# Loading a head's weights in three transfers instead of two

## The edit

The load of the mid and queries weights is split: one transfer (288 KB) for what the mid matmuls read, one (256 KB) for what the queries matmuls read, each with its own semaphore. Each is issued again when its own matmuls are done, and SyncE's order becomes mid, out, queries, store of b, store of a (every second head). The queries matmuls now wait for their own load. Besides, semaphores that live over two stages are taken from the object that runs the stages and are cleared at the end of the kernel.

```diff
+        wq_loaded = [sem(f"w_wq_loaded{s}") for s in range(2)]
...
+            def head_columns(k, a, b):
+                return d["head_weights"][k // 2][:, (k % 2) * HEAD_WIDTH + a:(k % 2) * HEAD_WIDTH + b]
+
             def load_mid(k):
-                sp.dma_start(mid_weights[:, k % 2, :], d["head_weights"][k // 2][:, (k % 2) * HEAD_WIDTH:(k % 2) * HEAD_WIDTH + MID_WIDTH]).then_inc(mid_loaded[k % 2], 16)
+                sp.dma_start(mid_weights[:, k % 2, :QC * (P + R)], head_columns(k, 0, QC * (P + R))).then_inc(mid_loaded[k % 2], 16)
+
+            def load_queries(k):
+                sp.dma_start(mid_weights[:, k % 2, QC * (P + R):], head_columns(k, QC * (P + R), MID_WIDTH)).then_inc(wq_loaded[k % 2], 16)
...
             for k in range(2):
                 load_mid(k)
                 load_out(k)
+                load_queries(k)
             clear_stale(sp)
             for k in range(H):
                 if k + 2 < H:
+                    sp.wait_ge(mid_mm, k + 1)
+                    load_mid(k + 2)
                     sp.wait_ge(b_mm, k + 1)
                     load_out(k + 2)
                     sp.wait_ge(a_mm, k + 1)
-                    load_mid(k + 2)
+                    load_queries(k + 2)
                 sp.wait_ge(b_lo, k + 1)
...
             def head_queries(k):
+                pe.wait_ge(wq_loaded[k % 2], 16 * (k // 2 + 1))
                 pe.wait_ge(mid_done, k + 1)
...
-                clear(sp, self.used)
+                clear(sp, self.used + self.shared)
         self.held.close()
+        self.lasting.close()
```

More of the change, by code:

```diff
@@ L467, in load_scales @@
                 sp.dma_start(scale_rows[:], scale_dram.rearrange("(o c) p -> o (c p)", o=1).broadcast_to([P, (N + KC) * P])).then_inc(rows_loaded, 16)
+            def head_columns(k, a, b):
+                return d["head_weights"][k // 2][:, (k % 2) * HEAD_WIDTH + a:(k % 2) * HEAD_WIDTH + b]
             def load_mid(k):
-                sp.dma_start(mid_weights[:, k % 2, :], d["head_weights"][k // 2][:, (k % 2) * HEAD_WIDTH:(k % 2) * HEAD_WIDTH + MID_WIDTH]).then_inc(mid_loaded[k % 2], 16)
+                sp.dma_start(mid_weights[:, k % 2, :QC * (P + R)], head_columns(k, 0, QC * (P + R))).then_inc(mid_loaded[k % 2], 16)
+            def load_queries(k):
+                sp.dma_start(mid_weights[:, k % 2, QC * (P + R):], head_columns(k, QC * (P + R), MID_WIDTH)).then_inc(wq_loaded[k % 2], 16)
             def load_out(k):
-                sp.dma_start(out_weights[:, k % 2, :], d["head_weights"][k // 2][:, (k % 2) * HEAD_WIDTH + MID_WIDTH:(k % 2 + 1) * HEAD_WIDTH]).then_inc(out_loaded[k % 2], 16)
+                sp.dma_start(out_weights[:, k % 2, :], head_columns(k, MID_WIDTH, HEAD_WIDTH)).then_inc(out_loaded[k % 2], 16)
             for k in range(2):
@@ L1884, in __init__, with sem @@
         self.nc, self.held, self.used = nc, ExitStack(), []
+        self.lasting, self.shared = ExitStack(), []
+    def sem(self, name):
+        self.shared.append(self.lasting.enter_context(self.nc.semaphore(name)))
+        return self.shared[-1]
     def run(self, build, *args):
@@ L1923, in program @@
             with ExitStack() as first:
-                sb1, _, sem1 = ring(first, nc)
+                sb1, _, _ = ring(first, nc)
                 tok = {"sum": sb1("tok_sum", [P, NT]), "neg_mean": sb1("tok_negmean", [P, NT]), "sq": sb1("tok_sq", [P, NT])}
@@ L1934, in program @@
                     with ExitStack() as loads:
-                        sb_in, _, sem_in = ring(loads, nc)
-                        w_in = weight_buffers(sb_in, sem_in)
+                        sb_in, _, _ = ring(loads, nc)
+                        w_in = weight_buffers(sb_in, stages.sem)
                         stages.run(stage_masked_attention, d, x_res, mean, rstd, ident, tok, w_in)
@@ L1944, in program @@
                         stages.run(stage_quantize, d, scr, x_res, rstd, tok, w_guT, w_dT, scale_rows, ident_b, qT, out_scale, w_in)
-                    h_in = head_buffers(sb1, sem1)
+                    h_in = head_buffers(sb1, stages.sem)
                     stages.run(stage_quantized_gated, d, x_res, w_guT, w_dT, scale_rows, ident_b, qT, out_scale,
```

## The computation

```python
# second layer: rows divided by their scale and rounded to FP8
w_scale = jnp.max(jnp.abs(Wr), axis=1, keepdims=True) / FP8_MAX
qw = _fp8(Wr / w_scale)

# third layer, for each of H = 16 heads
q_hk = (hidden_q @ Wq.T).reshape(b, s, H, K)
q_big = jnp.einsum('bshk,hkq->bshq', q_hk, w_kc_q)
q_r = jnp.einsum('bshq,hqr->bhsr', q_big, W_qr)
...
ctx_lat = jnp.einsum('bhsd,hkd->bshk', ctx_c, w_kc_kv)
out = ctx_lat.reshape(b, s, H * K) @ Wo.T
```

## Where the time went without the edit

| | |
|---|---|
| time, median of 3 runs | 1329.84 us (1327.7 to 1333.19) |
| time of the profiled execution | 1329.3 us |
| span of its profile | 1327.5 us |
| busy over the span | PE 85%, weight loads 64%, DVE 73%, ACT 53%, POOL 32% |
| mid matmuls of the first and of the last head start at | 72.2 and 193.7 us |
| load of a head's mid and queries weights, issue to landing | 544 KB, median 4.3 us (3.8 to 5.7) |
| load of a head's out weights | 320 KB, median 4.3 us |
| store of b, of a head | 512 KB, median 5.3 us |

### Its profile

How to read it: one execution, slowest core, us unless ns; L and a number is a source line. 1 busy time by engine, 2 the same in 40 slices (tenths; PEclk the granted TensorE clock), 3 DMA queues, 4 the chain that set the end, 5 groups by cost and what they waited for, 6 DMA issues and landing times. The chain is left out here.

```text
span 1327.5 us, 18857 instructions
## 1 busy us (share of the span) xinstructions
PE 1126.8 (85%) x5605; PEld 845.5 (64%) x5605; DVE 964.4 (73%) x1911; ACT 704.2 (53%) x1402; POOL 420.2 (32%) x390
## 2 busy tenths in 40 slices
PE   5556677988733589999999999999999999959998
PEld 1134553444222467888888888888888887737887
DVE  5888757999874267777777777777777777538886
ACT  4786675666522256656565655555556555412211
POOL 3541002454460143434333333333434333200000
PEclk9966768999775689999999999999999999979999
DMA  8555672000059955243442353332534331051001
GB/s 288 155 177 187 202 249 90 1 32 33 32 158 301 314 196 167 67 131 108 113 125 80 77 156 96 121 99 71 162 87 115 103 84 33 1 207 50 32 32 48
DMA packets 78971, 158.58 MB, mean 119 GB/s; under 512 B 9133, under 2 KB 37575, under 8 KB 78663
## 3 DMA queue, kind: packets, MB, share of 16 engines
q1 hardware_dynamic: 77159, 152.17, 37.6%
q0 software_dynamic: 1760, 5.77, 1.5%
HBM read 85.55 MB, written 38.81 MB: 94 GB/s over the span
## 5 line engine op out<-in xcount | busy, mean ns | idle before, releaser
L1316 POOL TENSOR_TENSOR l_prob<-l_prob,l_rinv 128x512 f32<-128x512 f32 x256 | 266.3, 1040 | 482.5 <-DVE l_rinv L1481 482.5
L1440 ACT ACTIVATE l_pT<-l_psp 128x512 fp32r<-128x512 f32 x256 | 153.3, 599 | 241.5 <-PE l_psp L1358 241.4
L1371 PE MATMUL l_psc<-l_pT,l_kv 128*128 128x512 f32 x768 | 242.4, 424 | 0.0
L1489 DVE TENSOR_REDUCE l_nmax<-l_pss 128x1 f32<-128x512 f32 x256 | 174.8, 683 | 64.2 <-PE l_pss L1351 59.9
L1493 DVE TENSOR_TENSOR l_pT<-l_psp,l_pT 128x512 fp32r<-128x512 f32 x256 | 176.5, 689 | 59.3 <-ACT l_pT L1440 58.7
L1388 PE MATMUL l_pso<-l_outw,l_cT 128*128 (+1 forms) x768 | 207.6, 394 | 3.1 <-DVE l_acc L1506 3.1
L1445 ACT ACTIVATE l_prob<-l_pss,l_nmax 128x512 f32<-128x512 f32 x256 | 175.3, 685 | 46.7 <-DVE l_nmax L1489 41.0
L1388 PEld LDWEIGHTS l_pso<-l_outw,l_cT 128*128 128x128 f32 x768 | 143.8, 188 | 38.1 <-DVE l_acc L1506 4.8
L1358 PE MATMUL l_psp<-ident,l_prob 128*128 128x128 f32 x1024 | 157.4, 276 | 10.4 <-POOL l_prob L1316 10.2
L1351 PE MATMUL l_pss<-l_kst,l_qst 128*128 128x512 f32 x512 | 161.6, 397 | 2.4 <-DMA l_kst<-l_kpair 1.2
L1358 PEld LDWEIGHTS l_psp<-ident,l_prob 128*128 128x128 f32 x1024 | 125.3, 141 | 56.0 <-POOL l_prob L1316 27.8
(11 more groups left out here) (196 smaller groups left out, 1766.3 us busy)
## 6 DMA issues: line engine op xcount, KB each, us to landing
l_kst<-l_kpair SPq DMA_DIRECT2D x128, 256.0 KB, 4.4
l_aw<-s_a SPq DMA_DIRECT2D x32, 512.0 KB, 3.3
w_midweights<-in_head_weights SPq DMA_DIRECT2D x16, 544.0 KB, 4.3
s_b<-w_bparts SPq DMA_DIRECT2D x16, 512.0 KB, 5.3
s_xT<-p_xT SPq DMA_DIRECT2D x16, 512.0 KB, 5.9
l_xT<-s_xT SPq DMA_DIRECT2D x16, 512.0 KB, 7.2
l_outw<-s_b SPq DMA_DIRECT2D x16, 512.0 KB, 7.3
w_outweights<-in_head_weights SPq DMA_DIRECT2D x16, 320.0 KB, 4.3
```

What stands on the lines that cost most here:

```text
L1316: pool.tensor_tensor(prob[:, j % 4, :], prob[:, j % 4, :], rinv[:, j % 4:j % 4 + 1].broadcast_to([P, S]), ALU.mult).then_inc(normed, 1)
L1371: ins = pe.matmul(ps_c[:, slot, :], kv[:, x, c, :], pT[:, slot, y, c, :], start=(c == 0 and m == 0), stop=(c == TPB - 1 and m == 2))
L1440: act.activation(pT[:, (at // 4) % 2, 0, :, (at % 4) * P:(at % 4 + 1) * P], ps_p[:, at % 2, :].rearrange("p (c n) -> p c n", n=P), ACT.Cop ...
L1489: dve.tensor_reduce(nmax[:, j % 4:j % 4 + 1], ps_s[:, j % 2, :], AX_X, ALU.max, negate=True).then_inc(max_done, 1)
```

## Forecast, written ahead of the run

ACT's 20.7 us of idle time from 130 to 205 us was taken to bound the gain; DVE's 6 us maximum and the hand-overs keep half, leaving about 10 us of gain: 1320 us predicted, range 1311 to 1328.

## On the chip

Change in run time: -1.5%.

The changed kernel takes 1310.53 us (median of 4, 1308.58 to 1314.55), the kernel before on the same chip 1330.66 us (median of 4): a ratio of 0.9849, 95% interval 0.9822 to 0.9875, or some 20 us less. The prediction had the direction and half of the size (1320 us, range 1311 to 1328).

The account below looks back on a forecast made before the run.

Parts of the forecast that it names:

- little could be won before 130 us: Quantizing stage, 90 to 130 us: DVE is busy 37.2 of 40 us, so little can be gained there.
- where no engine was full: Quantizing stage, 130 to 205 us: DVE busy 48.1 of 75 us, ACT 54.3, PE 49.8; the gain comes here.
- 22 of PE's 29.7 us of waiting for mid weights: Quantizing stage: PE loses some 22 of the 29.7 us it waits, in 12 waits, for a head's first weights.
- how many items earlier each load would be issued: Quantizing stage loads: odd heads get four or five items of lead instead of two or three; even ones keep about two.
- the store of a would still hold back the loads of even heads: Queue's program order: for every second head the transfer still comes after the a store, leaving about two items of lead.
- ACT's idle time from 130 to 205 us: Second half of the quantizing stage: ACT is idle 20.7 of 75 us, which bounds the gain.
- the 6 us maximum on DVE: Quantizing stage: DVE's 6 us maximum, together with the hand-overs, keeps half of ACT's 20.7 us; about 10 us are gained.
- the hand-overs between engines: Quantizing stage: passing work between engines, together with DVE's 6 us maximum, keeps half of ACT's 20.7 us of idle time.
- The other side: Quantizing stage: DVE and ACT set the rhythm, or a store holds even heads; about 1327 us; within 0.5% 0.29.

## Afterwards

### Why the prediction was half right

**Main cause.** The kernel before had a closed loop in its quantizing stage: the load of a head's weights waited for the queries matmuls of the head that had used the slot, and in PE's program order these stood behind the mid matmuls of the following head, which themselves waited for the load before. So one transfer stood in the turn of every head, and PE waited for it in 12 of the 14 turns, mostly until 4.2 to 4.8 us after its issue. From about 121 us on this set the rhythm of the stage, ACT's too. The change opens the loop by freeing the part that the mid matmuls read as soon as they are done. The number that shows it: with nothing changed but PE's order, so that most queries matmuls come ahead of the next head's mid matmuls, and with every transfer as before, the time fell from 1329.94 to 1315.62 us. The size of the transfer is the second part: with the three transfers but the old moment of issue, the mid matmuls started 2.9 to 3.0 us after the issue of the 288 KB in five of PE's eight waits (4.2 to 5.1 us in the others), and the time was 1320.77 us. The two parts, 14.3 and 9.2 us, do not add up to the 20 us of the change, since both shorten the same loop, and a floor stands at 1309.81 us, the time without any reload of these weights.

**Right: where.** The prediction said that little could be won before 130 us, where DVE was busy 37.2 of the 40 us from 90 us on, and that the gain would come where no engine was full. Up to ACT's last scaling of a gate or up block 1.3 us were won; from there to the end of the stage 18.5 us.

**Right: what PE loses.** It said that 22 of PE's 29.7 us of waiting for mid weights would go; 24.5 us went. It gave no sum for the 22 us and did not name the loop; it counted how many items earlier each load would be issued. It said also that the store of a would still hold back the loads of even heads; the longest wait left (2.76 us, at 156.80 us) was such a load.

**Wrong: how much of it becomes time.** The step that failed was this: ACT's idle time from 130 to 205 us, 20.7 us, bounds the gain, and "the 6 us maximum on DVE and the hand-overs between engines keep half of it", hence 10 us. The bound held, with some 20 us won; the half did not. Between the last gate and up block and the end of the stage, ACT's idle time fell from 24.9 to 7.9 us. The maximum keeps 4.07 us of the rest, in a wait of ACT for a transpose at 141.94 us, and it had kept 3.41 us in the kernel before too: a cost that stands in both kernels takes nothing from a difference. For the hand-overs at most 7.9 - 4.07 = 3.8 us are left. Before, ACT's and DVE's waits were in good part PE's wait for the transfer, passed on in program order, for they fell with it: ACT's for the mid product from 9.7 to 0.3 us, DVE's for ACT's scaled items from 25.0 to 12.2 us. An estimate by the loop, from the kernel before alone, would have been near: the transfer leaves the path, and the next limit is ACT's 60.71 us of work in that stretch plus the 3.41 us of the maximum, so 85.6 us become about 64 us; 67.1 us were measured, and 64.3 us without any reload. Halving was a guess where the trace gave a circle to follow.

**The other side showed its signs, but not its outcome.** It was that DVE and ACT, not the transfers, set the rhythm, or that the store of a still holds back the even heads, so that PE only waits for rounded items instead and the time stays. PE's wait for rounded items did grow, from 30.3 to 38.9 us, and 3.8 of the 5.2 us of waiting left are of even heads; but the time fell by 20 us. ACT was busy 71% of that stretch before (60.71 of 85.6 us), 79% with the smaller transfer alone (60.08 of 75.6), 86% with PE's order alone (59.15 of 69.1), 88% with the change (59.19 of 67.1), and 91% with no reload (58.66 of 64.3). Only at the end of this row does ACT set the pace.

**Buffers or order.** The kernel with only PE's order changed had the same buffers as the kernel before and lost 21.2 of the 29.7 us of waiting, so for these no further buffer was needed; whether a third slot would have done as much was not tried. The Trainium skill's page "Perfetto Trace Analysis", in "Optimization Strategy", says that the same gap, repeated on an engine that should be saturated, can mean too few buffers. The gaps repeated here, on PE and through it on ACT, and yet the order in which a slot was let go was enough to close most of them.

**Open.** PE worked at a higher clock in the same stretch, 0.75 instead of 0.66 granted, and was busy 46.22 instead of 57.43 us. The loop held PE's own matmuls too, so the clock may have shortened what was left of it; how much of the 20 us that gives was not tried. With the smaller transfer alone the clock was 0.68, PE was busy 52.58 us and 9.2 us were won; with PE's order alone it was 0.70, 48.24 us and 14.3 us. So in the second of these most of the gain came at a mean clock only little higher, but PE's busy time had fallen with the waits (from not quite complete records of the matmuls), and the two effects can't be told apart.

### What to carry to other kernels

When an engine waits for a load again and again, follow the chain back from the load's issue: if it ends at work that stands behind the same wait in the engine's program order, the wait is a closed loop and one whole transfer lies in each turn. Opening it shortened the stretch here by 18.5 of the 24.9 us by which it was longer than the next engine's busy time, not by half of them. Before you split or add a buffer, try the order: moving the last reader of a slot ahead of the next waiting instruction won 14.3 of 20 us here with no transfer and no buffer changed, though it made ACT wait once for 5.85 us. To size such a gain, add up the next engine's busy time in that stretch and those stalls that stay in both kernels.

### What was not expected of the hardware

Halving a transfer and letting it go earlier did not shorten its way from issue to landing in the changed kernel: its 288 KB took 4.5 us in the median from issue to landing, the 544 KB before 4.3 us, while the same 288 KB issued late took 2.9 us. The same bytes moved in a shorter stretch (274 instead of 218 GB/s), and loads and stores went out in bunches, as in the six issues between 150.42 and 153.14 us; that this is why was not tried. What the change bought was lead, not speed.

PE's idle time just before a group of matmuls does not by itself tell the clock of the group. In the kernel before, the group of six mid matmuls that followed 3.88 us of idle time at 139.19 us ran at a granted clock of 0.50 (1.2 GHz) and took 1.54 us; the one after 0.96 us of idle time at 169.56 us ran at 1.00 (2.4 GHz) and took 0.88 us. But the one after 1.76 us at 147.24 us ran at 1.00 and took 0.88 us, and the one after 1.55 us at 192.53 us at 0.50 and 1.54 us. Over the whole stage the matmuls were faster in the kernels in which PE waited less: the median of the queries matmuls, of which there are 128 in each kernel, fell from 421 to 276 ns with the change, and to 275 ns with PE's order alone or the smaller transfer alone.
